# Plain float32 products instead of split values in a vision-transformer block

## What was changed

No value is split any more. The rings and the weights hold plain float32, and each former set of three products is one plain float32 product. In the patch stage ScalarE copies the pieces 0, 2, 4 and 6 of a group with the columns side by side (each column's 512 tokens are contiguous), and VectorE the pieces 1, 3 and 5 as pairs of neighbouring columns (the 512 tokens of one column lie 8 bytes apart); each has two slots of the ring. SyncE loads an image slot again when TensorE has used the group's last piece. The experts' weights are turned and copied ahead of the last two groups. The variances are read from the turned tokens in PSUM, and ScalarE stores the turned tokens after the projections of the group. The class token's carry on GpSimd runs in one go.

```diff
-        ring_hi = sb("ring_hi", [P, 2, CK * GT], F32R)
-        ring_lo = sb("ring_lo", [P, 2, CK * GT], F32R)
-        w_hi = sb("w_hi", [P, PATCH * HID + 4 * HID], F32R)
-        w_lo = sb("w_lo", [P, PATCH * HID + 4 * HID], F32R)
+        ring = sb("ring", [P, 4, CK * GT])
+        w_patch = sb("w_patch", [P, PATCH * HID])
+        w_rest = sb("w_rest", [P, 4 * HID + E * HID + E])
...
+        NS, NV = (NCK + 1) // 2, NCK // 2
+        def scalar_slot(k):
+            return k // 2 % 2
+        def vector_slot(u, k):
+            return 2 + (u * NV + k // 2) % 2
+        def columns(slot):
+            return ring[0:ROWS, slot].rearrange("p (j t) -> p t j", j=CK)
+        def pairs(slot):
+            return ring[0:ROWS, slot].rearrange("p (m t q) -> p t m q", m=CK // 2, q=2)
+        def moving(slot, j):
+            if slot < 2:
+                return ring[0:ROWS, slot, j * GT:(j + 1) * GT]
+            return pairs(slot)[:, :, j // 2, j % 2]
...
 # SyncE, images of the groups 2 to 7
-                    sp.wait_ge(low_parts_ready, (i * 2 + u - 1) * NCK)
+                    sp.wait_ge(scalar_pieces_used, (i * 2 + u - 1) * NS)
                     load_images(sp, i * 2 + u, u)
...
 # ScalarE, pieces
-                        act.wait_ge(high_parts_used, n0 - 1)
-                        act.wait_ge(low_parts_ready, n0 - 1)
-                        act.activation(hi_chunk[0:ROWS, r], x_chunk[0:ROWS, u, :, k * CK:(k + 1) * CK], ACT.Copy
-                                       ).then_inc(high_parts_ready, 1)
+                    for k in range(0, NCK, 2):
+                        act.wait_ge(scalar_pieces_used, i * (2 * NS) + (u * NS + k // 2 - 1))
+                        act.activation(columns(scalar_slot(k)), x_chunk[0:ROWS, u, :, k * CK:(k + 1) * CK], ACT.Copy
+                                       ).then_inc(pieces_by_scalar, 1)
...
 # VectorE, pieces
-                dve.tensor_tensor(lo_chunk[0:ROWS, r], x_chunk[0:ROWS, u, :, k * CK:(k + 1) * CK],
-                                  hi_chunk[0:ROWS, r].bitcast(F32), ALU.subtract).then_inc(low_parts_ready, 1)
+            def piece(u, k):
+                dve.tensor_copy(pairs(vector_slot(u, k)), x_chunk[0:ROWS, u, :, k * CK:(k + 1) * CK].rearrange("p t (m q) -> p t m q", q=2)
+                                ).then_inc(pieces_by_vector, 1)
...
 # TensorE, products of a group
-                            for w in (w_hi, w_lo):
-                                a = (k * CK + j) * HID
-                                ins = pe.matmul(ps[:, u, :], w[:, a:a + HID], ring_hi[:, r, j * GT:(j + 1) * GT],
-                                                start=(k == 0 and j == 0 and w is w_hi), stop=False)
...
-                            ins = pe.matmul(ps[:, u, :], w_hi[:, a:a + HID], ring_lo[:, r, j * GT:(j + 1) * GT],
-                                            start=False, stop=(k == NCK - 1 and j == CK - 1))
+                    for j in range(CK):
+                        a = (k * CK + j) * HID
+                        ins = pe.matmul(ps[:, u, :], w_patch[0:ROWS, a:a + HID], moving(slot, j),
+                                        start=(k == 0 and j == 0), stop=(k == NCK - 1 and j == CK - 1))
+                    ins.then_inc(used, 1)
...
 # projections
-                pe.matmul(out_, x_h, w_hi[:, WP0:], start=True, stop=False)
-                pe.matmul(out_, x_h, w_lo[:, WP0:], start=False, stop=False)
-                pe.matmul(out_, x_l, w_hi[:, WP0:], start=False, stop=True).then_inc(projected, 1)
+                pe.matmul(ps[:, PR_BANKS[k] if n else CLS_BANK, :], tokens_of(n)[:, k * P:(k + 1) * P], w_proj_t, start=True, stop=True
+                          ).then_inc(projected, 1)
...
-                act.activation(ring_hi[:, n % 2, 0:src.shape[1]], src, ACT.Copy).then_inc(token_high_ready, 1)
...
-                pool.tensor_tensor(ring_lo[:, n % 2, 0:w], src, ring_hi[:, n % 2, 0:w].bitcast(F32), ALU.subtract
-                                   ).then_inc(token_low_ready, 1)
...
 # experts
-                    pe.matmul(o, x_h, w_hi[:, a:a + EG * HID], start=True, stop=False)
-                    pe.matmul(o, x_h, w_lo[:, a:a + EG * HID], start=False, stop=False)
-                    pe.matmul(o, x_l, w_hi[:, a:a + EG * HID], start=False, stop=True).then_inc(expert_groups_computed, 1)
+                    pe.matmul(ps[:, g, :], ring_of(n, k, k + 1), w_experts[:, g * EG * HID:(g + 1) * EG * HID], start=True, stop=True
+                              ).then_inc(expert_groups_computed, 1)
...
-                dve.tensor_tensor(ring_of(ring_lo, n, 0, NB), turned(n), ring_of(ring_hi, n, 0, NB).bitcast(F32),
-                                  ALU.subtract).then_inc(normed_low_ready, 1)
```

More of the change, by code:

```diff
@@ L194, in build @@
         patch_weights_turned = sem("patch_weights_turned")
-        patch_weights_high = sem("patch_weights_high")
-        patch_weights_low = sem("patch_weights_low")
+        patch_weights_by_scalar = sem("patch_weights_by_scalar")
+        patch_weights_by_vector = sem("patch_weights_by_vector")
         toeplitz_rows_stored = sem("toeplitz_rows_stored")
         toeplitz_copies_stored = sem("toeplitz_copies_stored")
[L199 to L202, removed]
+        pieces_by_scalar = sem("pieces_by_scalar")
+        pieces_by_vector = sem("pieces_by_vector")
+        scalar_pieces_used = sem("scalar_pieces_used")
+        vector_pieces_used = sem("vector_pieces_used")
         tokens_ready = sem("tokens_ready")
         expert_weights_turned = sem("expert_weights_turned")
[L205 to L208, removed]
+        expert_weights_stored = sem("expert_weights_stored")
         tokens_turned = sem("tokens_turned")
@@ L232, in build @@
         N_SMALL = 7
-        V_EPS, V_MEAN, V_FZERO, V_SELECT, V_HC, V_TWO, V_FP0, V_CLS, V_POS, V_MID, V_WPLO = (
-            1, 2, 3, 4, 5, 11, 12, 13, 14, 15, 16)
-        A_WPHI, A_F = 1, 2
+        V_EPS, V_MEAN, V_FZERO, V_SELECT, V_HC, V_TWO, V_FP0, V_CLS, V_POS, V_MID = (
+            1, 2, 3, 4, 5, 11, 12, 13, 14, 15)
+        A_F = 1
         T_POS, T_MEAN, T_F, T_F0 = 1, 2, 3, 5
@@ L288, in build @@
         EW_BANKS = [2, 3, 4, 7]
+        SW0 = 2 * ST * TOK
         def by_vector(n, k):
@@ L429, in build @@
         normed_tokens_turned = sem("normed_tokens_turned")
-        normed_high_ready = sem("normed_high_ready")
-        normed_low_ready = sem("normed_low_ready")
+        turned_tokens_stored = sem("turned_tokens_stored")
         logits_ready = sem("logits_ready")
@@ L461, in turned, with ring_of @@
             return ps[:, OHT_BANK, 2 * P:3 * P] if n == 0 else ps[:, TR4, :]
-        def ring_of(ring, n, k0, k1):
+        def ring_of(n, k0, k1):
             return ring[:, 0, CLS0:CLS0 + P] if n == 0 else ring[:, n % 2, k0 * P:k1 * P]
@@ L838, in experts_vector @@
             statistics(3)
-            low_parts(1)
-            low_parts(0)
             statistics(4)
@@ L885, in turn @@
                 if n >= 2:
-                    pe.wait_ge(normed_high_ready, rank(n))
-                    pe.wait_ge(normed_low_ready, rank(n))
+                    pe.wait_ge(turned_tokens_stored, rank(n))
                 for k in range(tiles(n)):
@@ L894, in logits @@
             def logits(n):
-                pe.wait_ge(normed_high_ready, rank(n) + 1)
-                pe.wait_ge(normed_low_ready, rank(n) + 1)
+                pe.wait_ge(turned_tokens_stored, rank(n) + 1)
                 if n >= 2:
                     pe.wait_ge(gates_ready, n - 1)
-                a = E * HID
                 for k in range(tiles(n)):
[L901 to L905, removed]
+                    ins = pe.matmul(ps[:, lg_bank(n), k * E:(k + 1) * E], ring_of(n, k, k + 1), w_switch, start=True, stop=True)
                 ins.then_inc(logits_ready, 1)
@@ L945, in experts @@
                 r = rank(t)
-                x_h, x_l = (ring_of(q, n, k, k + 1) for q in (ring_hi, ring_lo))
                 for g in range(EG):
@@ L1020, in _ @@
             sp.dma_start(toep_rows.rearrange("i a v r -> (a v) i r"), f_rows).then_inc(toeplitz_rows_stored, 16)
-            sp.wait_ge(prepared_by_vector, V_WPLO)
+            sp.wait_ge(prepared_by_vector, V_MID)
             sp.wait_ge(prepared_by_tensor, T_F0)
-            sp.wait_ge(patch_weights_low, NCK)
+            sp.wait_ge(patch_weights_by_scalar, NS)
+            sp.wait_ge(patch_weights_by_vector, NV)
             sp.wait_ge(toeplitz_rows_stored, 16)
@@ L1055, in _ @@
         def _(pool):
[L1057 to L1060, removed]
             def zero_slot(q, half):
@@ L1066, in zero_slot @@
                             ).then_inc(toeplitz_blocks_zeroed, 1)
-            pool.wait_ge(rings_zeroed, 6)
-            pool.wait_ge(low_parts_ready, (NG - 1) * NCK)
+            pool.wait_ge(pieces_by_scalar, (NG - 1) * NS)
+            pool.wait_ge(pieces_by_vector, (NG - 1) * NV)
             for half in (1, 0):
@@ L1073, in _ @@
             pool.wait_ge(toeplitz_blocks_zeroed, 2 * NQ)
```

(162 more changed lines are left out.)

33 lines of the change are left out of this document (5 added, 28 removed).

## The computation

```python
# x: (64, 3, 224, 224) float32
patches = x.reshape(B, 3, 8, 28, 8, 28).transpose(0, 2, 4, 1, 3, 5).reshape(B, 64, 2352)
h = concat([class_token, patches @ W.T + b], axis=1) * pos_embed          # (64, 65, 128)
# attention: projections to 4 x 128, three causal convolutions, each multiplied by a projection
z = einsum('btw,wvs->btvs', layernorm(h), W_proj)
f = einsum('tw,wvs->tvs', positional_encoding, W_filt)
y = z[..., 0]
for i in range(3):
    y = causal_convolution(y, f[..., i]) * z[..., i + 1]
h = h + y
# experts: route each token to the best of 16, at most int(1.2 * N / 16) tokens each
xf = layernorm(h).reshape(N, 128)
probs = softmax(xf @ switch_w.T + switch_b)
routes, p = argmax(probs), max(probs)
keep = place_in_expert < capacity
h = h + where(keep, expert_w[routes] @ xf + expert_b[routes], xf) * p
```

## Baseline

| | |
|---|---|
| median of 3 runs | 562.87 us (562.46 to 564.09) |
| profiled execution | 563.67 us |
| its span | 561.7 us |
| granted TensorE clock, mean | 0.919 |
| PE busy | 412.9 us (74%) |
| DVE (VectorE) busy | 456.7 us (81%) |
| ACT (ScalarE) busy | 356.1 us (63%) |
| POOL (GpSimd) busy | 138.5 us (25%) |

### One profiled run, no edit

The page is one execution under the profiler, slowest core; times in us unless marked ns, Lnnn a source line. Parts: engine busy times, 40 slices in busy tenths (PEclk is TensorE's granted clock), DMA queues, the critical chain, the costliest instruction groups (busy, mean ns, idle before and its releaser), DMA issues.

```text
span 561.7 us, 6268 instructions
## 1 busy us (share of the span) xinstructions
PE 412.9 (74%) x1925; PEld 308.9 (55%) x1925; DVE 456.7 (81%) x656; ACT 356.1 (63%) x411; POOL 138.5 (25%) x181
## 2 busy tenths in 40 slices
PE   2457776777687778687766655988549889999994
PEld 1335453555465556555443333988537566677653
DVE  5459996999799998999888784325699989999996
ACT  2289996999799979999398887002224634443431
POOL 8000000000000000050204320002663446676565
PEclk9869998999989998999888775999959989999999
DMA  7969465727574666637300000477000000000001
GB/s 246 230 178 240 111 195 156 200 77 195 147 198 127 173 170 177 192 158 142 49 1 1 1 0 1 76 121 105 4 0 1 2 19 20 15 5 20 20 19 40
DMA packets 78096, 53.76 MB, mean 96 GB/s; under 512 B 29254, under 2 KB 77078, under 8 KB 77846
## 3 DMA queue, kind: packets, MB, share of 16 engines
q1 hardware_dynamic: 77126, 52.92, 37.2%
q10 hardware_dynamic: 944, 0.53, 0.3%
HBM read 51.11 MB, written 5.47 MB: 101 GB/s over the span
## 4 chain that ended last, share of the span: by engine, by line
DVE 35%; ACT 18%; SPq 17%; PE 14%; issue 9%; DMA 5%; POOL 1%; DVEq 0%; POOLq 0%; ACTq 0%
SPq L247 15%; DVE ring_lo L1266 12%; ACT ring_hi L1141 8%; DVE arena L788 8%; PE ps L1551 5%; ACT arena L1187 5%; DMA arena<-in_x_dram 3%; ACT ring_hi L1130 3%; PE ps L954 2%; DVE arena L1352 2%; SPq L270 2%; DMA arena<-toeplitz_copies 2%; PE ps L956 1%; PE ps L955 1%; PE ps L1459 1%
## 5 line engine op out<-in xcount | busy, mean ns | idle before, releaser
L1266 DVE TENSOR_TENSOR ring_lo<-arena,ring_hi 84x2048 fp32r<-84x2048 f32 x56 | 214.2, 3861 | 30.3 <-ACT ring_hi L1141 16.3
L1141 ACT ACTIVATE ring_hi<-arena 84x2048 fp32r<-84x2048 f32 x42 | 161.0, 3897 | 19.0 <-DMA arena<-in_x_dram 11.7
L1459 PE MATMUL ps<-ring_lo,w_hi 128*128 128x512 f32 x224 | 68.1, 426 | 52.3 <-DVE ring_lo L1266 52.3
L1453 PE MATMUL ps<-ring_hi,w_hi 128*128 128x512 f32 x224 | 91.6, 409 | 18.5 <-ACT ring_hi L1130 12.4
L1453 PE MATMUL ps<-ring_hi,w_lo 128*128 128x512 f32 x224 | 90.7, 405 | 0.0
L1459 PEld LDWEIGHTS ps<-ring_lo,w_hi 128*128 128x128 f32 x224 | 38.3, 190 | 81.2 <-DVE ring_lo L1266 76.1
L788 DVE COPY_PREDICATED arena<-arena,ps 128x512 f32<-128x512 int32 x99 | 72.2, 734 | 7.5 <-ACT arena L618 0.7
L954 PE MATMUL ps<-w_hi,ring_hi 128*128 128x512 f32 x132 | 59.5, 451 | 7.5 <-DVE arena L788 7.5
L1065 POOL MEMSET arena<- 64x1024 f32 x8 | 7.3, 950 | 229.9 <-DVE ring_lo L1266 229.9
L1453 PEld LDWEIGHTS ps<-ring_hi,w_hi 128*128 128x128 f32 x224 | 44.2, 197 | 30.7 <-ACT ring_hi L1130 13.4
L1130 ACT ACTIVATE ring_hi<-arena 84x2048 fp32r<-84x2048 f32 x14 | 54.2, 3917 | 10.8 <-DMA arena<-in_x_dram 9.2
(11 more groups left out here) (172 smaller groups left out, 590.7 us busy)
## 6 DMA issues: line engine op xcount, KB each, us to landing
arena<-in_x_dram SPq DMA_DIRECT2D x192, 196.0 KB
arena<-toeplitz_copies SPq DMA_DIRECT2D x48, 128.0 KB, 3.9
toeplitz_copies<-toeplitz_rows SPq DMA_DIRECT2D x1, 3072.0 KB
out_dram<-h SPq DMA_DIRECT2D x14, 128.0 KB, 2.4
arena<-in_L_tok_W_dram SPq DMA_DIRECT2D x1, 1176.0 KB, 6.4
con<-in_constants_dram SPq DMA_DIRECT2D x1, 297.5 KB, 3.2
arena<-in_L_attn_W_proj_dram ACTq DMA_DIRECT2D x1, 256.0 KB, 6.6
arena<-in_L_attn_W_filt_dram ACTq DMA_DIRECT2D x1, 192.0 KB, 6.9
```

The source lines that it names most:

```text
L1141: act.activation(hi_chunk[0:ROWS, r], x_chunk[0:ROWS, u, :, k * CK:(k + 1) * CK], ACT.Copy).then_inc(high_parts_ready, 1)
L1266: dve.tensor_tensor(lo_chunk[0:ROWS, r], x_chunk[0:ROWS, u, :, k * CK:(k + 1) * CK], hi_chunk[0:ROWS, r].bitcast(F32), ALU.subtract).then_ ...
L1453: ins = pe.matmul(ps[:, u, :], w[:, a:a + HID], ring_hi[:, r, j * GT:(j + 1) * GT], start=(k == 0 and j == 0 and w is w_hi), stop=False)
L1459: ins = pe.matmul(ps[:, u, :], w_hi[:, a:a + HID], ring_lo[:, r, j * GT:(j + 1) * GT], start=False, stop=(k == NCK - 1 and j == CK - 1))
```

## Expected

In the patch stage TensorE was to replace ScalarE and VectorE as the limit, beside the image slots' cycle. Patch stage -10 us, projections -5, experts +7, convolution unchanged: -8 us, 555 us, 80% range 542 to 574.

## On the chip

Run time went up by 27.9%.

The changed kernel takes 721.27 us (median; 720.23 to 722.22) against 563.48 us before: the ratio is 1.2786, 95% interval 1.2727 to 1.2845, 158 us slower. I had forecast 555 us.

| stage | before, us | after, us | difference |
|---|---|---|---|
| start and eight groups of images | 271 | 401 | +130 |
| normalisation and projections | 76 | 101 | +25 |
| convolution | 55 | 55 | 0 |
| experts | 160 | 162 | +2 |

The account below looks back on a forecast made before the run.

Parts of the forecast that it names:

- the price of a product: Patch stage, TensorE: 12 plain products of a group at 1.0 us and the other 16 at 0.9, together 26.5 us.
- The way to a slower kernel: Patch stage: columns two apart cost 1.37 us per product, a group takes 31 us of TensorE, kernel near 580 us; slower 0.26.
- The image slots: Patch stage: TensorE frees the slot, two groups take 58 us instead of 59, the last group 26.5 instead of 32: -10 us.
- The projections: Projections: ScalarE, busy for 27.5 of 30 us, loses one copy per group: -5 us.
- The experts: Experts: 132 products go from 97 to 123 us, TensorE's sum is 139 us and it limits: +7 us.

## Looking back

### Why the prediction was wrong

**The main cause: the patch products ran at half the clock, because they use 84 rows of the array.** The change multiplies only the 84 rows that hold values; before, the operands were padded with zeros to 128. At 1.2 GHz an instruction with 512 columns took 0.85 us and a group of images 48 us of TensorE, and eight groups made the patch stage 130 us longer. With the rows padded with zeros to 128 again, and nothing else, the kernel fell from 721.3 to 577.1 us, the clock of the stage rose from 0.54 to 0.95 and a group took 26.3 us. From the other side, the kernel before rose from 563.5 to 612.8 us, at a clock of 0.52 in the stage, when its split products alone were cut to 84 rows. It is therefore not the plain float32 product.

**The step that failed: the price of a product was carried over with its clock.** The prediction put 28 plain products of a group at 0.9 to 1.0 us each, 26.5 us, from products over 128 rows at full clock. Measured: 48 us in the changed kernel. The diff showed `w_patch[0:ROWS, ...]` and the profile before showed 128-row products beside 84-row copies; the prediction drew nothing from either. With 128 rows the step itself was good: 0.86 us for columns side by side, 0.90 for columns two apart, 24.6 us for a group (16 x 0.86 + 12 x 0.90), and 26.3 with the first microseconds of low clock.

**Rising and holding are two things.** Four products of 128 rows, which nothing uses, were put ahead of each group of 84-row products. Where they stood directly ahead of the group it took 24.7 us; where a pause of 12 us lay between, the same work took 48.2 us. With all eight the kernel took 601.6 us instead of 721.3, for all the extra work. So 84-row products kept a clock that was up and did not lift one that was down. This explains why the changed kernel was at full clock for one group, after its expert weights had been turned with 128-row transposes, and lost it in a pause of 3 us. The pause is not what sets 84 rows apart: in the kernel before, 128-row products too lost the clock in a pause of 1.8 us, but had it back after about 4 us of work, while 84-row products did not get it back in 48 us. The longest that 84-row products held the clock without 128-row work between them is one group, 24 to 25 us; longer was not run. The Trainium skill, "TensorE: Matmul & The Clock Gate", Part 1, says that "the default state is throttled, and activity releases the throttle". The traces agree with the default: the first transposes of the changed kernel, from 9 to 13 us, took 421 ns each, as those at a clock of 0.50 at 321 us did, although the profile's clock row reads full there. But TensorE was busy for all of 287 us at 0.50, so a busy engine is not by itself the activity that lifts the clock, and here the measurement decides. The loss of time is the engine's clock and nothing that depends on the rows otherwise: at full clock, 84-row products took 24.7 us a group, and 128-row products 24.6.

**The way to a slower kernel that the prediction named was not the one.** It feared that columns two apart would cost 1.37 us a product. At full clock they cost 0.90, 5% above columns side by side; at half clock both took 0.85 us an instruction, two to a product. The 1.37 had been worked out from a product with columns three apart.

**The image slots: right.** Forecast were two groups in 58 us and 10 us gained by the end of the patch stage, at full clock. With the products over 128 rows it was 57.6 us, and the stage ended at 258 us instead of 271, so 13 us were gained.

**The projections: forecast -5 us, measured +25, the second cause.** The forecast counted the copy that ScalarE loses and missed what the new order does. The products now read the tokens themselves and not a split copy, so ScalarE stores the turned tokens of a group over them only at the end, after that group's last move; a later turn on TensorE waits for that store, and stands in its program ahead of products that do not need it. In the kernel with 128-row products, putting the turn behind two of these products shortened the stage from 100.5 to 77 us and the kernel from 577.1 to 554.0 us. The forecast gain of 5 us was not seen in any run: ScalarE's busy time in the stage fell by 4 to 5 us, the stage stayed at 77 us against 76.

**The experts: forecast +7 us, measured +2.** The forecast let TensorE limit there with 132 plain products at 0.93 us. TensorE does limit: while the changed kernel works on one group of tokens, 16.0 us, it is busy throughout by the profile, where before it was busy for 14.8 of 16.1 us. But a plain product takes 0.86 us, 9 us less over the 132, which is more than the 5 us by which the forecast was too high. TensorE is busy for 141.4 us of the stage instead of 127.7.

With the rows padded and the turn moved the kernel takes 554.0 us, 0.984 of before. That it stands next to the forecast of 555 us is in part luck: the patch stage gained 13 us and not 10, the projections lost 1 us and did not gain 5, and the experts lost 1 us and not 7, and these differences cancel. The forecast did not hold for the kernel in the diff.

### What to carry to other kernels

Before a product's price is carried from one shape to another, compare the rows of the array as well as the columns, and look at the granted clock of the stretch: a TensorE at 100% busy with a clock of 0.5 is not at its limit. Zeros up to 128 rows cost five memsets on GpSimd, 11.3 us while the first images were still being loaded, and here bought 144 us; zeros up to 96 rows bought 142. Where an engine runs its program in order, a wait that an instruction brings along delays everything behind it; ask of each new wait which independent work could stand ahead of it.

### What the hardware showed unexpectedly

- Products over 84 rows did not lift the clock in 287 us of unbroken work; over 96 and over 128 rows, after the same wait for the first images, it was up within about 8 us. Where between 84 and 96 the border lies, or whether whole blocks of 32 rows are what counts, was not tried.
- A pause of 3 us ahead of a group was enough to bring 84-row products back to 0.50 until the stage's end, and in the kernel before with 84-row products a pause of 1.7 us was enough. 128-row products lost the clock in such a pause too (1.8 us, in the kernel before), but came back after a few microseconds. In the kernel with the rows padded to 128, each wait for new images cost about 2 us in this way (26.3 against 24.6 us a group).
- VectorE's copy of a piece, written as pairs of neighbouring columns, took 1.23 us for 84x2048 values, where its subtraction to separate columns had taken 3.86 and ScalarE's copy to separate columns takes 3.78. Whether the layout or the operation makes the difference was not separated.
